# Reordering the tile loop of a graph attention layer, and its last stage by pairs of blocks

## What was changed

In the tile loop the radial product of tile t+1 opens a step on TensorE and the aggregation follows behind the values of tile t-1; z1 and z2 run for tile t+2; destination and source part run for tile t+1 and the message product for tile t+1, a full step ahead of the alpha product of tile t, which closes the step. The lists of VectorE and ScalarE are put in a new order: VectorE scales first, then adds the quarter for tile t-1, prepares the one-hot of tile t+2, accumulates, makes the message, weighs, and takes its piece of `soft` last. ScalarE opens a step with the Silu of tile t-1.

The last stage works by pairs of blocks, fully unrolled: rows of x come in chunks of 14 blocks into one buffer and are stored from it in chunks, sums come over two DMA queues, the bias of the values is projected once and then scaled per node, and products run a pair ahead.

```diff
@@ -1153,34 +1153,42 @@
                     dve.scalar_tensor_tensor(run[:, r, 1], run[:, r, 0], keep[:, bass.ds(2 * a + 1, 1)], rad_ps[:, 1, CE:CE + AW],
                                              ALU.mult, ALU.add).then_inc(s_run, 1)
 
+                def add_quarter(g, j):
+                    t = G * g + j
+                    dve.wait_ge(s_a, t + 1)
+                    dve.wait_ge(s_sil, t + 1)
+                    dve.scalar_tensor_tensor(sil[:, j % 8], a_ps[:, :], 0.25, sil[:, j % 8], ALU.mult, ALU.add).then_inc(s_al, 1)
+
+                def message(g, j):
+                    t = G * g + j
+                    dve.wait_ge(s_xT, t + 1)
+                    dve.wait_ge(s_rads, t + 1)
+                    need(dve, s_v, t - 1)
+                    dve.tensor_tensor(msgT[:, j % 2], xT_ps[:, :], rads[:, j % 2], ALU.mult).then_inc(s_msg, 1)
+
                 def step(g, j):
                     t = G * g + j
-                    q = j % 2
-                    if there(t):
-                        dve.wait_ge(s_xT, t + 1)
-                        dve.wait_ge(s_rads, t + 1)
-                        need(dve, s_v, t - 1)
-                        dve.tensor_tensor(msgT[:, q], xT_ps[:, :], rads[:, q], ALU.mult).then_inc(s_msg, 1)
+                    if there(t) and there(t + 1):
+                        scale_rad(*later(g, j, 1))
+                    if there(t - 1):
+                        add_quarter(*later(g, j, -1))
+                    if there(t) and there(t + 2):
+                        prepare_hotT(*later(g, j, 2))
+                    if there(t - LAG):
+                        accumulate(*later(g, j, -LAG))
+                    if there(t) and there(t + 1):
+                        message(*later(g, j, 1))
                     if there(t - LAG + 1):
                         weigh(*later(g, j, 1 - LAG))
-                    if there(t - LAG):
-                        accumulate(*later(g, j, -LAG))
-                    if there(t) and there(t + 2):
-                        prepare_hotT(*later(g, j, 2))
                     if group(g - 1):
                         soft(g - 1, j)
-                    if there(t):
-                        dve.wait_ge(s_a, t + 1)
-                        dve.wait_ge(s_sil, t + 1)
-                        dve.scalar_tensor_tensor(sil[:, j % 8], a_ps[:, :], 0.25, sil[:, j % 8], ALU.mult, ALU.add).then_inc(s_al, 1)
-                        if there(t + 1):
-                            scale_rad(*later(g, j, 1))
                 dve.memset(run[:, R - 1, 1], 0.0)
                 dve.memset(carry[:, :], -BIG).then_inc(s_clear, 1)
                 dve.wait_ge(s_clear, 1)
                 prepare_hotT(0, 0)
                 prepare_hotT(0, 1)
                 scale_rad(0, 0)
+                message(0, 0)
                 stream(dve, step)
 
             @block.scalar
@@ -1210,8 +1218,20 @@
                     at = 32 * (j % 4) + H * (j // 4)
                     act.activation(wval[:, j % 2, :, :, AH], wT[:, :, at:at + H], ACT.Copy).then_inc(s_pc, 1)
 
+                def smooth(g, j):
+                    t = G * g + j
+                    act.wait_ge(s_a, t + 1)
+                    need(act, s_sc, 4 * g + j // 4 - 1)
+                    act.activation(sil[:, j % 8], a_ps[:, :], ACT.Silu, bias=ba[:, :]).then_inc(s_sil, 1)
+
                 def step(g, j):
                     t = G * g + j
+                    if there(t - 1):
+                        smooth(*later(g, j, -1))
+                    if there(t) and there(t + 2):
+                        first(*later(g, j, 2))
+                    if there(t - 1):
+                        copy_values(*later(g, j, -1))
                     if group(g - 1) and j == 11:
                         n = g - 1
                         act.wait_ge(s_wp, n + 1)
@@ -1221,16 +1241,8 @@
                         act.wait_ge(s_wT, n + 1)
                     if there(t - LAG + 1):
                         copy_weights(*later(g, j, 1 - LAG))
-                    if there(t) and there(t + 1):
-                        first(*later(g, j, 1))
-                    if there(t - 1):
-                        copy_values(*later(g, j, -1))
-                    if there(t):
-                        act.wait_ge(s_a, t + 1)
-                        need(act, s_sc, 4 * g + j // 4 - 1)
-                        act.activation(sil[:, j % 8], a_ps[:, :], ACT.Silu, bias=ba[:, :]).then_inc(s_sil, 1)
-                        if there(t + 1):
-                            second(*later(g, j, 1))
+                    if there(t) and there(t + 2):
+                        second(*later(g, j, 2))
                     if group(g - 1) and j == 9:
                         n = g - 1
                         act.wait_ge(s_soft, KS * n + 17)
@@ -1238,6 +1250,8 @@
                         act.activation(drop[:, :], drop[:, :], ACT.Exp).then_inc(s_exp, 1)
                 first(0, 0)
                 second(0, 0)
+                first(0, 1)
+                second(0, 1)
                 stream(act, step)
 
             @block.tensor
@@ -1259,7 +1273,7 @@
                     t = G * g + j
                     pe.wait_ge(s_h2, t + 1)
                     need(pe, s_rads, t)
-                    need(pe, s_run, 2 * (t - LAG))
+                    need(pe, s_run, 2 * (t - LAG - 1))
                     for i in range(2):
                         rows = slice(FC * i, FC * (i + 1))
                         last = pe.matmul(rad_ps[:, i, 0:CE], lhsT=w3[rows, :], rhs=h2[rows, j % 2], start=True, stop=True,
@@ -1322,42 +1336,56 @@
                         pe.wait_ge(s_soft, KS * n + 20)
                         pe.matmul(misc_ps[:, 0:H], lhsT=drop_hot[:, :], rhs=drop_w[:, :], start=True, stop=True).then_inc(s_fp, 1)
 
+                def alpha_in(g, j):
+                    t = G * g + j
+                    pe.wait_ge(s_msg, t + 1)
+                    need(pe, s_al, t)
+                    pe.matmul(a_ps[:, :], lhsT=wa[:, :], rhs=msgT[:, j % 2], start=True, stop=True).then_inc(s_a, 1)
+
+                def values(g, j):
+                    t = G * g + j
+                    need(pe, s_vout, t)
+                    for s in range(SUB):
+                        last = pe.matmul(v_ps[:, s * P:(s + 1) * P], lhsT=msgT[:, j % 2, s * P:(s + 1) * P], rhs=wv[:, :], start=True, stop=True)
+                    last.then_inc(s_v, 1)
+
+                def src_part(g, j):
+                    pe.wait_ge(s_gath[j % U], 64 * (4 * g + j // U) + 64)
+                    for s in range(SUB):
+                        last = pe.matmul(xT_ps[:, s * P:(s + 1) * P], lhsT=gath[:, j % U, s], rhs=ident[:, :], is_transpose=True,
+                                         start=False, stop=True, skip_group_check=True)
+                    last.then_inc(s_xT, 1)
+
                 def step(g, j):
                     t = G * g + j
-                    q = j % 2
-                    if there(t):
-                        pe.wait_ge(s_gath[j % U], 64 * (4 * g + j // U) + 64)
-                        for s in range(SUB):
-                            last = pe.matmul(xT_ps[:, s * P:(s + 1) * P], lhsT=gath[:, j % U, s], rhs=ident[:, :], is_transpose=True,
-                                             start=False, stop=True, skip_group_check=True)
-                        last.then_inc(s_xT, 1)
-                        if there(t + 1):
-                            z1(*later(g, j, 1))
+                    if there(t) and there(t + 1):
+                        radial(*later(g, j, 1))
+                    if there(t) and there(t + 2):
+                        z1(*later(g, j, 2))
+                    if there(t - 1):
+                        values(*later(g, j, -1))
                     if there(t - LAG):
-                        if there(t):
-                            pe.wait_ge(s_rads, t + 1)
+                        if there(t) and there(t + 1):
+                            pe.wait_ge(s_rads, t + 2)
                         aggregate(*later(g, j, -LAG))
-                    if j % 4 == 0 and there(t - 1):
-                        scores(g if j else g - 1, j // 4 - 1 if j else 3)
+                    if there(t) and there(t + 2):
+                        z2(*later(g, j, 2))
+                    if there(t) and there(t + 1):
+                        dst_part(*later(g, j, 1))
+                        src_part(*later(g, j, 1))
+                    if j % 4 == 1 and there(t - 2):
+                        scores(g if j > 1 else g - 1, j // 4 - 1 if j > 1 else 3)
                     if group(g - 1):
                         soft(g - 1, j)
                     if there(t):
-                        pe.wait_ge(s_msg, t + 1)
-                        need(pe, s_al, t)
-                        pe.matmul(a_ps[:, :], lhsT=wa[:, :], rhs=msgT[:, q], start=True, stop=True).then_inc(s_a, 1)
-                        if there(t + 1):
-                            z2(*later(g, j, 1))
-                        need(pe, s_vout, t)
```

(181 more changed lines are left out.)

## The computation

```python
message = msg_src[edge_src] + msg_dst[edge_dst]              # 400000 x 128
rad_w = silu(silu(edge_scalars @ w1 + b1) @ w2 + b2) @ w3 + b3
message = message * edge_attr * rad_w
msg_h = (message @ w_sep + b_sep).reshape(n_edges, 8, 32)
alpha = smooth_leaky_relu(msg_h[:, :, :16]); value = msg_h[:, :, 16:]
score = einsum('ehk,ahk->eh', alpha, alpha_dot)
att = segment_softmax(score, edge_dst, n_nodes)[..., None]
out = segment_sum(value * att, edge_dst, n_nodes)
return x + out.reshape(n_nodes, 128) @ w_proj + b_proj
```

## Baseline

| what | value |
|---|---|
| time, median of 3 runs | 5488.83 us |
| profiled execution: time / span | 5489.81 / 5488.0 us |
| PE (TensorE) busy | 5179.0 us (94%) |
| DVE (VectorE) busy | 4238.9 us (77%) |
| POOL (GpSimd) busy | 3678.3 us (67%) |
| ACT (ScalarE) busy | 2116.6 us (39%) |
| scaling of the radial product, L1119, VectorE | 832 x 750 ns |
| message product, L1163, VectorE | 832 x 692 ns |
| weighing, L1127 and L1133, VectorE | 832 x 682 ns and 832 x 686 ns |
| DMA moved | 964.98 MB, 176 GB/s on average |

### Profiler output for the unedited kernel

One profiled execution on the slowest core, in us unless ns is written; L12 is line 12 of the kernel. 1 busy time (PEld: TensorE's weight loads), 2 busy tenths in 40 slices (PEclk: granted clock), 3 DMA queues, 4 the chain that ended last, 5 costly groups with the idle time before them and its releaser, 6 DMA issues. The chain is left out here.

```text
span 5488.0 us, 138814 instructions
## 1 busy us (share of the span) xinstructions
PE 5179.0 (94%) x34846; PEld 3975.4 (72%) x34846; DVE 4238.9 (77%) x8975; ACT 2116.6 (39%) x4816; POOL 3678.3 (67%) x3687
## 2 busy tenths in 40 slices
PE   4589999999999999999999999999999999999966
PEld 3557777777777777777777777777777777777753
DVE  5547888878788787878888787877878777877877
ACT  1434343433434343433434343443434334343411
POOL 2467777767777677767777677776777767777614
PEclk8699999999999999999999999999999999999955
DMA  5566666666666666666667666666666666666724
GB/s 149 149 171 184 183 188 180 188 171 187 181 187 187 174 185 181 188 177 185 182 185 187 176 186 180 188 179 177 186 177 190 179 181 180 186 182 183 180 63 112
DMA packets 1079224, 964.98 MB, mean 176 GB/s; under 512 B 191252, under 2 KB 913976, under 8 KB 1078079
## 3 DMA queue, kind: packets, MB, share of 16 engines
q1 hardware_dynamic: 951899, 719.19, 47.2%
q0 software_dynamic: 108784, 223.44, 16.5%
q10 hardware_dynamic: 17716, 13.00, 0.8%
HBM read 809.06 MB, written 149.13 MB: 175 GB/s over the span
## 5 line engine op out<-in xcount | busy, mean ns | idle before, releaser
L1045 POOL DMA_INDIRECT gath<-msg_src,idx x3328 | 3500.0, 1052 | 1435.2 <-issue 969.2
L1192 ACT ACTIVATE h<-z_ps,b 128x256 f32<-128x256 f32 x832 | 394.6, 474 | 1866.1 <-PE z_ps L1250 1849.3
L1291 PE MATMUL rad_ps<-wval,hot 128*128 128x136 f32 x6656 | 949.3, 287 | 63.1 <-DVE rads L1119 38.0
L1231 ACT ACTIVATE sil<-a_ps,ba 128x512 f32<-128x512 f32 x832 | 572.6, 688 | 1057.7 <-PE a_ps L1347 1048.5
L1291 PEld LDWEIGHTS rad_ps<-wval,hot 128*128 128x128 f32 x6656 | 854.5, 195 | 84.5 <-issue 80.2
L1352 PEld LDWEIGHTS v_ps<-wv,msgT 128*128 128x128 f32 x6656 | 876.7, 192 | 44.1 <-issue 0.5
L1347 PE MATMUL a_ps<-msgT,wa 128*128 128x512 f32 x1664 | 892.1, 618 | 8.6 <-DVE msgT L1163 8.6
L1352 PE MATMUL v_ps<-wv,msgT 128*128 128x128 f32 x6656 | 879.6, 275 | 0.0
L1119 DVE SCALAR_TENSOR_TENSOR rads<-rad_ps,b,ea_bc 128x512 f32<-128x512 f32 x832 | 623.8, 750 | 283.2 <-PE rad_ps L1265 274.4
L1163 DVE TENSOR_TENSOR msgT<-xT_ps,rads 128x512 f32<-128x512 f32 x832 | 575.7, 692 | 316.9 <-PE xT_ps L1331 296.0
L1175 DVE SCALAR_TENSOR_TENSOR sil<-a_ps,sil 128x512 f32<-128x512 f32 x832 | 571.6, 687 | 220.1 <-ACT sil L1231 178.2
(11 more groups left out here) (220 smaller groups left out, 4745.3 us busy)
## 6 DMA issues: line engine op xcount, KB each, us to landing
ea_bc<-ea_rows SPq DMA_DIRECT2D x832, 256.0 KB
win<-msg_dst SPq DMA_DIRECT2D x1664, 96.0 KB
sums<-run SPq DMA_DIRECT2D x832, 136.0 KB
rel_bc<-rel_rows SPq DMA_DIRECT2D x832, 128.0 KB
attr<-in_edge_attr_t SPq DMA_DIRECT2D x1664, 32.0 KB
gath<-msg_src,idx POOLq DMA_INDIRECT x3328
msg_dst<-dst_parts SPq DMA_DIRECT2D x98, 96.0 KB, 1.8
pen_g<-pen_rows SPq DMA_DIRECT2D x208, 32.1 KB
```

The lines of the kernel that those rows point to most:

```text
L1045: pool.indirect_dma_start(gath[:, u, s], None, msg_src, bass.IndirectOffsetOnAxis(ap=idx[:, j // 8, at:at + 1], axis=0)).then_inc(s_gath[u ...
L1231: act.activation(sil[:, j % 8], a_ps[:, :], ACT.Silu, bias=ba[:, :]).then_inc(s_sil, 1)
L1291: last = pe.matmul(rad_ps[:, i, CE:CE + AW], lhsT=hot[:, j % 2, s], rhs=wval[:, j % 2, s].rearrange("p h k -> p (h k)"), start=(r == 0), s ...
```

## On the chip

The changed kernel takes 5816.66 us (median of 8 runs, 5807.98 to 5821.81) against 5487.25 us (5480.86 to 5490.14): the ratio is 1.06, 95% interval [1.0588, 1.0611], 329 us slower. The profiled execution spans 5811.1 us.

What follows compares the result with a forecast made beforehand. It took TensorE to bound the tile stage, with a new ring of dependences adding waits: 5488.83 + 190 + 45 - 40 + 30 - 60 = 5654 us. It predicted 5650 us, 8 in 10 between 5420 and 5720, slower 0.68.

Steps and rivals of the forecast that it cites:

- this ring: Tile loop: aggregate, z2, destination and source part, message, weighing, softmax piece, scaling, next aggregate; 5.2 us, 6.5 us with a scan.
- the scan term: Tile loop: five of 16 steps carry a scan or two row passes, TensorE waits some 4 us a group, +190 us.
- the rest of TensorE's order: TensorE in the tile loop: the matmuls stay the same, so little can be won there; no term in the sum.
- exponential ahead of the next first activations: Tile loop: the exponential stands ahead of the next step's first activations, about 1 us a group, +45 us.
- drain: weighing behind accumulation: Drain: weighing no longer runs beside the aggregate, 1.2 us in 28 steps, some +30 us.
- last stage by pairs: Last stage: a pair should take about 1.8 to 2.2 us, less the wait for x rows; some 60 us saved.
- old waits for the scaled tile merging into the new ones: Tile loop: today's 40 us of TensorE waits for the scaled radial tile merge into the new waits, -40 us.
- bare step: Tile loop: today's 5.90 us from aggregate to aggregate holds a small softmax product; without it about 5.6 us.
- The way to the other side: Tile loop: TensorE's modelled busy time hides 78 us of waiting that the change removes, scans absorbed: 5340 us; faster 0.28.

## Afterwards

### Why the prediction was right in its mechanism and wrong in its size

The main cause of the 329 us: in the new order the long pieces of the segment softmax on VectorE (2, 3, 4, 7 and 8: four scans and a step of row passes) stand in a ring of dependences that closes once per step. The aggregation on TensorE is followed by the source part of the next tile; the message product waits for that; weighing, a piece of softmax and the scaling of the radial product follow on VectorE; and the next aggregation waits for the scaling. With these five pieces moved ahead of the accumulation, where VectorE waits for the aggregation anyway, and nothing else changed, the kernel took 5553.25 us instead of 5816.66: 263 us of the loss. With the ring shortened on TensorE instead (the destination part taken out from between aggregation and source part, to right behind the radial product) it took 5642.08 us.

The prediction named this ring and the direction, and forecast 5650 us (5420 to 5720); measured were 5816.66. The step that failed is the size of the scan term: it held that TensorE waits some 4 us in each of 48 groups, 190 us, and moving the five pieces won 263 us. That the rest of TensorE's order would neither win nor lose anything failed as well, by 43 us. Term by term:

| term of the sum | forecast | measured | by which run |
|---|---|---|---|
| scans in the ring | +190 | +263 | the five pieces ahead of the accumulation |
| exponential ahead of the next first activations | +45 | +38 | piece 9, which the exponential waits for, moved too |
| drain: weighing behind accumulation | +30 | +34 | weighing put back in the drain |
| last stage by pairs | -60 | -37 | new last stage on the old loop |
| quiet steps (no softmax work, no scores) | 0 | +43 | destination part behind the radial product |
| old waits for the scaled tile merging into the new ones | -40 | about -12 | the rest to 329 |

Each measured number is the difference of two runs; the exponential, the drain and the quiet steps were measured with the five pieces already moved. The last row is what remains of 329 us, and no run isolates it; with the five pieces moved, TensorE's waits for the scaled radial tile are 7.1 us against 38.0 in the kernel before. Of the 164 us that the forecast lacked, 73 lie in the scan term, 43 in the quiet steps, 28 in the last row, 23 in the last stage and 4 in the drain, and the exponential gives 7 back.

- **The scan term was mis-sized by the bare step, not by the ring.** The prediction put a ring with a scan at 6.5 us; the five steps with the long pieces take 6.38 to 6.69 us, so that held. It set against it a bare step of 5.6 us, from a step of 5.90 us that held a small softmax product. A quiet step takes 5.39 us before and 5.48 us after. So each of the five steps lost 0.90 to 1.21 us, 5.26 us a group; the prediction's own two numbers give 0.9 a step and 4.5 a group, which it took as some 4. And 50 groups of the loop pay this, not 48: 50 times 5.26 us are 263 us, what the run measured.
- **That little could be won or lost by TensorE's own order was wrong by 43 us.** A quiet step became 0.09 us longer than in the old order, some 72 us if each of the 803 steps of the loop that aggregate pays it (an estimate). Moving the destination part back behind the radial product won 43 us, and it also let the radial product wait 26.5 us for the accumulation, against 2.8. The z1 matmul behind the radial product, which fills 64 rows, takes 301 ns on the mean; with the bfloat16 destination part behind the radial product, as in the old order, z1 is back at 278 ns and the quiet step at 5.39 us.
- **The exponential was right.** Forecast were 45 us, and with the subtraction ahead of it moved to an earlier place the kernel took 38 us less; the step behind the exponential fell from 6.75 to 5.92 us. On ScalarE it holds up the Silu behind it by its own length and a table load of 1283 ns. The Trainium skill ("ScalarE: Activation LUTs", What ACT_TABLE_LOAD costs) gives about 1283 ns for the load and about 1380 ns for a drain with it. The trace agrees with the load; the activation behind it started 0.02 us after the load's end, so a drain behind it is not seen here.
- **The drain was right:** 119 us instead of 85, and back to 87 with weighing ahead of accumulation again.
- **The last stage was a gain, but 37 us and not 60.** A pair takes 1.85 us, as forecast, but every seventh 4.00 us, since VectorE first adds the bias of the projection to a chunk of 14 blocks (2.31 us); the mean is 2.08. The start was priced too low: from the last accumulation to the first division 30 us pass, against 8 before. On ScalarE's queue the rows of x go out ahead of its sums, in issues of some 3 us each, and VectorE has no sums for 18.56 us; no run changed this order, so what it costs is not shown. The rows of that start, and one of the additions, in the changed kernel:

```profile
5691.64 3.11 ACTq L1417 DMA_DIRECT2D rows_x<-in_x  x1
5694.79 3.12 ACTq L1418 DMA_DIRECT2D rows_x<-in_x  x1
...
5699.28 4.59 ACTq L1424 DMA_DIRECT2D agg<-sums  x5
5701.91 0.17 DVE L1467 TENSOR_SCALAR den<-agg 128x16 f32<-128x16 f32 x1 [18.56 <-DMA agg<-sums]
...
5713.76 2.31 DVE L1486 TENSOR_TENSOR rows_x<-rows_x,bproj 128x1792 f32<-128x1792 f32 x1
```

- **The way to the other side did not come:** waiting that TensorE's modelled busy time hides, and that the new order would free, was put at 0.1 us a tile, with the scans absorbed. The quiet step of 5.39 us became longer, not shorter, and the scans were not absorbed.

### What to carry to other kernels

Before an engine's list is reordered, walk the dependences once around from an instruction to its next turn, and sum every instruction that stands between on each engine; work that nobody in the ring waits for, like these scans, belongs where the engine waits anyway, here ahead of the accumulation. Set such a ring against the shortest step that the trace shows, not against one that holds other work: the difference of two long numbers carries the forecast. Here the ring of 6.5 us against the 5.39 us of a quiet step before gives, as an estimate, 278 us over five steps of 50 groups, where 263 were measured. A steady loop and its drain can want different orders: here weighing ahead of the accumulation in the 28 steps of the drain alone won 34 us.

### What the runs showed that was not expected

The product that stands behind a matmul of 64 rows matters: with a float32 one there (z1) a quiet step took 0.09 us more than with the bfloat16 destination part, and exchanging them won 43 us over the kernel. It fits that the first weight load is not overlapped there, and that a float32 load takes 190 ns against 98 for a bfloat16 one; the runs moved the product and not the load, so this part is a reading and not shown.
